# Moving GpSimd's computation of the head coefficients from the spectrum's block to the block of column moments

## What was changed

GpSimd's call of `head_coefficients` moves from the block of `spectrum` to the block of `column_moments`, where the filters that it reads are being loaded. The function itself is unchanged.

```diff
@@ column_moments @@
             for k, n in enumerate(("l1_m0", "l1_m1")):
                 sp.dma_start(t.mlp[:, k * NS:(k + 1) * NS], m.dram[n]).then_inc(s.head_in, 16)
+        @block.gpsimd
+        def _(pool):
+            head_coefficients(pool, m, t, s)
+
         @block.vector
         def _(dve):
             with dve.Fori(0, N // 16) as c:
@@ spectrum @@
     with nc.Block() as block:
-        @block.gpsimd
-        def _(pool):
-            head_coefficients(pool, m, t, s)
-
         @block.vector
         def _(dve):
             for sem in (s.sp_inner, s.sp_outer):
```

## What the kernel has to compute

```python
def _fno_layer(x, conv_w, skip_w, oh, ow, inner_norm=False, act=False):
    skip = jnp.einsum('bixy,oi->boxy', x, skip_w)
    skip = _fourier_resize(skip, oh, ow)
    xf = _spectral_conv(x, conv_w, oh, ow)
    ...
    y = xf + skip
    ...
    return y
...
xn = _inorm(xa, norm1_w, norm1_b)
k = _fno_layer(xn, Kcw, Ksw, Hs, Ws)
q = _fno_layer(xn, Qcw, Qsw, Hs, Ws)
v = _fno_layer(xn, Vcw, Vsw, H, W)
```

## The kernel as it stood

| | |
|---|---|
| median of three runs | 2283.93 us (2283.51 to 2285.76) |
| the profiled execution, own time | 2281.47 us |
| its span | 2279.6 us |
| PE, DVE, ACT, POOL busy | 82%, 70%, 65%, 24% |
| granted TensorE clock, mean | 0.933 |
| block of `column_moments` | about 284.9 to 312.1 us |
| block of `spectrum` | about 331.1 to 434.5 us |

### Its profile

One profiled execution on the slowest core, in us unless ns is written; L12 is line 12 of the kernel. 1 busy time (PEld: TensorE's weight loads), 2 busy tenths in 40 slices (PEclk: granted clock), 3 DMA queues, 4 the chain that ended last, 5 costly groups with the idle time before them and its releaser, 6 DMA issues. The chain is left out here.

```text
span 2279.6 us, 53126 instructions
## 1 busy us (share of the span) xinstructions
PE 1870.3 (82%) x16246; PEld 1397.2 (61%) x16246; DVE 1607.1 (70%) x4215; ACT 1487.1 (65%) x3680; POOL 539.6 (24%) x801
## 2 busy tenths in 40 slices
PE   3999817879987999999969988714888985889898
PEld 2666517778875999999746666511366632346643
DVE  5777677889976888888544678874686487457346
ACT  2777503288879888888755577733765653666676
POOL 1555314000000000000331223241265421136321
PEclk9999959889999999999979999956999998899999
DMA  4000010030000000000000012132221143222067
GB/s 168 1 0 0 0 57 0 1 148 0 0 1 0 2 0 0 0 0 0 1 1 2 2 30 30 29 47 73 99 78 70 57 145 99 106 79 89 22 202 240
DMA packets 56114, 107.14 MB, mean 47 GB/s; under 512 B 9936, under 2 KB 13008, under 8 KB 54352
## 3 DMA queue, kind: packets, MB, share of 16 engines
q1 hardware_dynamic: 46800, 96.34, 11.8%
q0 software_dynamic: 4608, 8.39, 2.6%
q10 hardware_dynamic: 4608, 1.16, 0.3%
HBM read 55.53 MB, written 50.33 MB: 46 GB/s over the span
## 5 line engine op out<-in xcount | busy, mean ns | idle before, releaser
L1348 PE MATMUL bank<-l_pt,X 128*128 128x128 f32 x2176 | 265.6, 275 | 0.0
L1282 DVE SCALAR_TENSOR_TENSOR X<-X 128x256 f32<-128x256 f32 x544 | 227.2, 479 | 46.1 <-ACT X L1311 45.8
L1348 PEld LDWEIGHTS bank<-l_pt,X 128*128 128x128 f32 x2176 | 254.2, 192 | 0.0
L1311 ACT ACTIVATE X<-X 128x256 f32 (+1 forms) x544 | 232.1, 501 | 3.3 <-PEq L1163 3.3
L1390 POOL TENSOR_TENSOR Y<-Y,X 128x512 f32 x32 | 40.0, 1268 | 764.7 <-ACT X L1425 764.7
L1089 PE MATMUL bank<-X,l_q 128*128 128x128 f32 x1280 | 156.5, 278 | 9.6 <-DVE l_q L1043 9.6
L1089 PEld LDWEIGHTS bank<-X,l_q 128*128 128x128 f32 x1280 | 150.3, 194 | 10.8 <-DVE l_q L1043 9.9
L2254 PE MATMUL bank<-l_ws_parts,l_pj_high 64*128 64x256 f32 x1024 | 126.6, 307 | 30.4 <-POOL l_pj_low L2239 13.3
L1337 PE MATMUL bank<-c_eye,X 128*128 128x128 f32 x1088 | 143.1, 275 | 5.6 <-DVE X L1282 5.6
L1043 DVE SCALAR_TENSOR_TENSOR l_q<-X,l_q 128x256 f32<-128x256 f32 x320 | 132.2, 479 | 4.4 <-ACT l_q L1118 3.9
L1118 ACT ACTIVATE l_q<-X 128x256 f32<-128x256 f32 x320 | 133.6, 493 | 0.0
(11 more groups left out here) (332 smaller groups left out, 4836.1 us busy)
## 6 DMA issues: line engine op xcount, KB each, us to landing
chunks_kept<-l_nz_x SPq DMA_DIRECT2D x64, 256.0 KB, 2.0
gates_kept<-l_pj_g SPq DMA_DIRECT2D x64, 256.0 KB, 2.0
l_ot_x<-chunks_kept SPq DMA_DIRECT2D x64, 256.0 KB, 3.3
l_ot_g<-gates_kept SPq DMA_DIRECT2D x64, 256.0 KB, 3.9
X<-in_x SPq DMA_DIRECT2D x4, 2048.0 KB, 14.4
x_kept<-Y SPq DMA_DIRECT2D x8, 1024.0 KB, 10.6
l_pt<-x_kept POOLq DMA_DIRECT2D x32, 256.0 KB, 4.3
out_x<-l_ot_o SPq DMA_DIRECT2D x32, 256.0 KB, 2.1
```

Of the source, the lines that this page charges most:

```text
L1282: last = dve.scalar_tensor_tensor(out=values[:, g % 2, n, :], in0=t.xs_flat[:, ds(2 * p + 1, 1), :].rearrange("p a n -> p (a n)"), scalar= ...
L1311: ins = act.activation(values[:, g % 2, n, :], t.xs_flat[:, ds(2 * p, 1), :].rearrange("p a n -> p (a n)"), ACT.Identity, scale=t.v[:, ds( ...
L1348: mm = pe.matmul(m.ps[4 + 2 * par + b][:, 0:N], v_sb[:, g % 2, b, n * P:(n + 1) * P], t.pt[:, b, 4 * g + n, :], start=(g == 0 and n == 0), ...
```

## Measured

New time over old: 1.0031, so close to no change.

The changed kernel takes 2289.89 us (median of 8 runs, 2288.0 to 2293.69); the kernel before takes 2283.41 us beside it (8 runs, 2280.55 to 2285.76). The ratio is 1.0031 with a 95% interval of 1.002 to 1.0042: slower by 6.5 us, at least by 4.6. The profiled execution after the change took 2288.81 us, with a span of 2287.0 us.

A forecast was written before the change was run, and what follows sets the result against it. The prediction took each block to last as long as its longest engine. The column moments' block would cost +22.3 us and the spectrum's block give back 14.8: +7.5 us, 2291.4 us, range 2287.5 to 2296.

The forecast's parts named there:

- The first step: At every block's end: a barrier of all engines, so each block lasts as long as its longest engine; costs are summed per block.
- The way in which the prediction could have failed most: Column moments' block: its end holds no other engine, only the 14.8 us count, giving 2269.1 us; faster by over 0.2%: 0.05.
- The first term: Column moments' block: GpSimd's chain, started after the loads, ends near 334.3, so the next block starts 22.3 us later.
- 2294 to 2296 us: Column moments' block: the time if the statistics hold GpSimd up while both run (14 us).
- The second term: Spectrum's block: VectorE's scaling, no longer beside GpSimd, gives back 14.8 us, nearly all on the path.
- eight chunks: Spectrum's block, VectorE's groups at 339.34 and 375.26: eight chunks apart, 35.9 us, against 21.1 us for eight undisturbed ones.

## Afterwards

### Why the prediction was right, and where its terms were off

**What made the kernel slower.** GpSimd's chain of small instructions takes 36 us. In the block of the column moments it can start only when the loads have landed, at 297.3 us, and so ends at 333.3 us, while VectorE's statistics end at 312.1 us. All engines wait for it at the block's end: VectorE's idle time before the next block's first instruction is 21.63 us where it was 0.31. That costs 21.3 us. The spectrum's block gives 15.0 us back, because VectorE's scaling is no longer held up there. The difference is 6.3 us by the traces, 6.5 by the medians (2283.41 to 2289.89 us; ratio 1.0031, 1.002 to 1.0042).

**The first step, that the longest engine ends each block, held.** It was read from GpSimd having nothing to do and yet starting only with the spectrum's block. With half of the chain moved, same instructions in all, the first block cost 2.0 us instead of 21.3, VectorE's wait there shrank from 21.63 to 2.31 us, and the kernel was faster than before (2279.06 us, ratio 0.9981, 0.9969 to 0.9993; 5.9 us less in the stretch around the change). The way in which the prediction could have failed most, that the first block's end would hold nobody (2269 us), did not come about.

**The first term, what the first block costs, was 1.0 us too large.** It was given as +22.3 and measured +21.3. The chain starts at 297.3 instead of the estimated 297.7: the last loads land 7.2 us after their issue and not 7.6, and the estimate was also 0.2 us above its own sum (289.9 + 7.6 = 297.5). And the chain takes 36.0 us (297.29 to 333.29) where 36.6 was taken, a figure that no row gave. Beside VectorE's scaling it had taken 37.0, so VectorE held GpSimd up by no more than 1 us.

**The statistics and GpSimd did not disturb each other.** The prediction left this open, with 2294 to 2296 us if they did. Sixteen statistics take 3.22 us beside GpSimd, at 302.15 us in the changed kernel, and 3.21 us at the same place without it:

```profile
302.13 3.21 DVE L1454 BATCH_NORM_STATS2 bst<-Y  x16 [0.15 <-issue]
```

In the Trainium skill, SBUF — State Buffer, section "Who interferes with whom", a VectorE instruction with at most one SBUF input, outside the 2-port performance modes, does not contend with GpSimd. These statistics have one input, and the trace agrees; in which mode they run no run shows.

**The second term, what the spectrum's block gives back, was right.** It was given as -14.8 us, from eight chunks that took 35.9 us where eight undisturbed ones take 21.1; the block got 15.0 us shorter. The 5.01 us for four scalings, which the prediction named as the duration beside GpSimd, is the longest of them: others took 3.32 to 4.42 us, and one, beside short instructions, 1.11 us. The sum was right because it took the length of eight whole chunks and not that duration. With the coefficients left out altogether, and nothing moved, the spectrum's block took 89.1 us against 103.6 before and 88.6 after the change: the gain is the chain's absence, and not another state in which the engines reach the block. The loss itself is VectorE's scaling waiting for instructions of GpSimd. With 26 multiplications of 1.33 us in the chain's place, a scaling took 1.49 us at the median, where it takes 0.35 in the changed kernel, and ten of each passed in the same 12 us; the block took 109.8 us. With 29 memsets of 1.03 us it took 94.1 us. The same section of the Trainium skill states that VectorE in a 2-port performance mode contends with GpSimd, and that the later of the two "fully blocks" until the other's instruction is done. The multiplications agree with it; beside the memsets nearly two scalings pass in the time of one memset (four in 2.46 us), so there the measurement shows less than a full block. No run shows in which mode the scaling runs.

How much of the 15.0 us is the waiting itself and how much is TensorE at a lower granted clock was not separated. With the chain the mean granted clock was 0.82 in the first 37 us of the block, without it 0.92. Right behind the chain, where VectorE was undisturbed, TensorE was busy all the time but the granted clock stood at its lower level, 0.50 (1.2 GHz), from 368.1 to 371 us, and was back at 1.00 (2.4 GHz) from 372 us on. So a part of the loss came after the waiting. The prediction's eight chunks reach to 375.26 us and hold both parts.

### What to carry to other kernels

Work that is off the critical path of one block costs nothing only as long as it ends before that block's longest engine and slows nothing that this engine waits for: in its old place the chain ended long before the block did, and still cost 15.0 us. Before moving such work, take the time at which its inputs have landed, add its length, and compare with the end of the other engines in the new block. A chain may be cut at the seam: here moving only the first half, which ended 2 us behind the statistics, gave a faster kernel (2279.06 us), while the whole made it slower (2289.89 us). And an engine's busy time may be waiting in disguise: instructions of fixed size that go from 1.11 us for four to 5.01 us tell of a neighbour.

### What the runs showed of the hardware beyond what was expected

- VectorE's scaling of 128x128 float32 in SBUF passes once for each 128x544 multiplication of GpSimd (1.49 us each beside multiplications of 1.33 us), but nearly twice for each memset of 1.03 us (four in 2.46 us).
- The same length of GpSimd's work cost between 15.0 us (the real chain, 37.0 us with many short instructions) and 21.2 us (26 equal multiplications, 36.7 us) in the same block: the loss depends on the instructions' kind and size, not on GpSimd's busy time alone.
- VectorE's batch statistics were not slowed by GpSimd: 3.22 us for sixteen with it, 3.21 without.
